# Token-mixer tables for 32 positions at a time in a one-core vision layer: two tables instead of three, kept in PSUM, and another order of ScalarE's work

## What was changed

- Tables are made for 32 positions (two blocks) at a time; there are eight such chunks instead of four.
- The tables "j" and "a" become one table "ja" of 12 powers, beside "p" of 16. The working tables (`tabs`) and `vj_a` lie in PSUM, `p_tab` (real and imaginary) in SBUF. One operation now often takes the real and the imaginary part.
- The angle products (position times power) are made by ScalarE with 28 scaled copies per chunk, a chunk ahead (`turns`), except for the first chunk; VectorE reduces all angles, GpSimd none.
- Exponentials are taken for chunk 0, and then once for all of the other 224 positions.
- Squares and the norm of w, in the set-up, move from VectorE to GpSimd; signs go into a fused operation.
- ScalarE moves out both halves of the last block before it takes sines; weights are rounded at blocks 2 to 11, and GpSimd takes their low parts one block later.

```diff
-HC = 64
+HC = 32
 HB = 16
...
-        GROUPS = ("j", "p", "a")
-        EXPS = {"j": list(range(NJ)), "p": [NJ * i for i in range(NI)], "a": [NI * NJ * a for a in range(NA)]}
+        WEIGHT_BLOCKS = range(2, 2 + NW)
+        GROUPS = ("ja", "p")
+        EXPS = {"ja": list(range(NJ)) + [NI * NJ * a for a in range(NA)], "p": [NJ * i for i in range(NI)]}
         COLS, total = {}, 0
         for name in GROUPS:
             COLS[name] = slice(total, total + HC * len(EXPS[name]))
             total += HC * len(EXPS[name])
-        FIRST_POWER = {"j": 0, "p": NJ, "a": NJ + NI}
+        FIRST_POWER = {"ja": 0, "p": NJ + NA}
...
-        pim = sb("pim", [P, 2, HC, NI])
-        vj_a = sb("vj_a", [P, 2, HC, NJ])
+        p_tab = sb("p_tab", [P, 2, 2, HC, NI])
         vj_b = sb("vj_b", [P, 2, HC, NJ])
-        turn = sb("turn", [P, total])
-        tab_a = sb("tab_a", [P, total])
-        tab_b = sb("tab_b", [P, total])
-        mag = sb("mag", [P, total])
+        turn = {name: sb(f"turn_{name}", [P, HC, len(EXPS[name])]) for name in GROUPS}
+        mag = {name: sb(f"mag_{name}", [P, SEQ, len(EXPS[name])]) for name in GROUPS}
...
-        pre = [ctx.enter_context(nc.psum_tensor(f"pre{i}", [P, HC, NI], F32)) for i in range(2)]
-        za = [ctx.enter_context(nc.psum_tensor(f"za{i}", [P, NB, 2, HB * NA], F32)) for i in range(2)]
+
+        tab_space = {name: ctx.enter_context(nc.psum_tensor(f"tab_{name}", [P, 2, 512], F32)) for name in GROUPS}
+        tabs = {name: tab_space[name][:, :, 0:HC * len(EXPS[name])].rearrange("q r (h e) -> q r h e", h=HC) for name in GROUPS}
+        vj_a = ctx.enter_context(nc.psum_tensor("vj_ps", [P, 2, HC, NJ], F32))
+        za = ctx.enter_context(nc.psum_tensor("za", [P, 2, NB, 2, HB * NA], F32))
...
+            pool.wait_ge(wim_ready, 1)
+            pool.tensor_tensor(w_sq, wim[:], wim[:], ALU.mult).then_inc(wi_squared, 1)
+            pool.wait_ge(steps_ready, 1)
+            pool.tensor_tensor(inv2, dtw[:, 1, :], dtw[:, 1, :], ALU.mult).then_inc(wr_squared, 1)
+            pool.wait_ge(wi_squared, 1)
+            pool.wait_ge(wr_squared, 1)
+            pool.tensor_tensor(inv2, inv2, w_sq, ALU.add).then_inc(norms_ready, 1)
 
...
                         vt2[:, n % 2, t * HE:(t + 1) * HE].rearrange("q h (i j) -> q h i j", i=NI),
-                        pim[:, n // NB % 2, h:h + HE, :].unsqueeze(3).to_broadcast([P, HE, NI, NJ]),
+                        p_tab[:, n // NB % 2, 1, h:h + HE, :].unsqueeze(3).to_broadcast([P, HE, NI, NJ]),
                         vj_b[:, n // NB % 2, h:h + HE, :].unsqueeze(2).to_broadcast([P, HE, NI, NJ]),
                         ALU.mult).then_inc(vt2_ready, 1)
-                if n % NB == 0 and n + NB < NBLK:
-                    angles(n // NB + 1, "j")
-                if n % NB and low < NW:
+                if n - 1 in WEIGHT_BLOCKS:
                     low_part(low)
                     low += 1
+            if NBLK - 1 in WEIGHT_BLOCKS:
+                low_part(low)
 
...
-            def magnitudes(chunk, name):
-                x = dre[:, chunk * HC:(chunk + 1) * HC]
-                table = group(mag, name)
+            def magnitudes(hs, name):
                 for e, power in enumerate(EXPS[name]):
-                    ins = act.activation(table[:, :, e], x, ACT.Exp, scale=float(power))
+                    ins = act.activation(mag[name][:, hs, e], dre[:, hs], ACT.Exp, scale=float(power))
                 ins.then_inc(exps_ready[name], 1)
 
+            def turns(chunk, name):
+                act.wait_ge(trig_ready[name], chunk)
+                for e, power in enumerate(EXPS[name]):
+                    ins = act.activation(turn[name][:, :, e], dimt[:, chunk * HC:(chunk + 1) * HC], ACT.Copy, scale=float(power))
+                ins.then_inc(turn_ready[name], 1)
+
             def trigonometry(chunk, name):
-                cols = COLS[name]
+                (ta, tb), t = (tabs[name][:, i] for i in range(2)), turn[name]
                 act.wait_ge(angle_ready[name], chunk + 1)
-                act.activation(tab_a[:, cols], turn[:, cols], ACT.Abs).then_inc(abs_ready[name], 1)
+                act.activation(ta, t[:], ACT.Abs).then_inc(abs_ready[name], 1)
                 if name == "p":
-                    act.activation(tab_b[:, cols], turn[:, cols], ACT.Sin, scale=-TURN)
+                    act.activation(tb, t[:], ACT.Sin, scale=-TURN)
                     act.wait_ge(abs_ready[name], chunk + 1)
-                    act.activation(tab_a[:, cols], tab_a[:, cols], ACT.Sin, scale=-TURN, bias=half_pi[:, 0:1]).then_inc(trig_ready[name], 1)
+                    act.activation(ta, ta, ACT.Sin, scale=-TURN, bias=half_pi[:, 0:1]).then_inc(trig_ready[name], 1)
                 else:
-                    act.activation(tab_b[lo, cols], turn[lo, cols], ACT.Sin, scale=TURN)
+                    act.activation(tb[lo], t[lo], ACT.Sin, scale=TURN)
                     act.wait_ge(abs_ready[name], chunk + 1)
-                    act.activation(tab_b[up, cols], tab_a[up, cols], ACT.Sin, scale=-TURN, bias=half_pi[up, 0:1]).then_inc(abs_read[name], 1)
-                    act.activation(tab_a[lo, cols], tab_a[lo, cols], ACT.Sin, scale=-TURN, bias=half_pi[lo, 0:1])
+                    act.activation(tb[up], ta[up], ACT.Sin, scale=-TURN, bias=half_pi[up, 0:1]).then_inc(abs_read[name], 1)
+                    act.activation(ta[lo], ta[lo], ACT.Sin, scale=-TURN, bias=half_pi[lo, 0:1])
                     act.wait_ge(abs_read[name], chunk + 1)
-                    act.activation(tab_a[up, cols], turn[up, cols], ACT.Sin, scale=-TURN).then_inc(trig_ready[name], 1)
+                    act.activation(ta[up], t[up], ACT.Sin, scale=-TURN).then_inc(trig_ready[name], 1)
 
...
-                magnitudes(0, name)
-            act.wait_ge(consts_ready, NEXP + 1)
+                magnitudes(slice(0, HC), name)
+            act.wait_ge(consts_ready, NEXP + 5)
             act.wait_ge(step_turn, 1)
-            act.activation(step_sc[:, 1, :], g_im[:], ACT.Sin, scale=-TURN)
-            act.activation(step_sc[:, 2, :], g_im[:], ACT.Sin, scale=-TURN / 2).then_inc(half_ready, 1)
+            act.activation(step_sc[:, 1, :], g_im[:, 0, :], ACT.Sin, scale=-TURN)
+            act.activation(step_sc[:, 2, :], g_im[:, 0, :], ACT.Sin, scale=-TURN / 2).then_inc(half_ready, 1)
             for name in GROUPS:
                 trigonometry(0, name)
...
-            for chunk in range(NCH):
-                first, more = chunk * NB, chunk + 1 < NCH
-                if more:
-                    act.wait_ge(scaled, 3 * (chunk + 1))
-                    magnitudes(chunk + 1, "j")
-                    magnitudes(chunk + 1, "a")
-                if chunk:
-                    move_out(first - 1, 0)
-                if more:
-                    magnitudes(chunk + 1, "p")
-                if chunk:
-                    move_out(first - 1, 1)
-                high_parts([3 * chunk])
-                if more:
-                    trigonometry(chunk + 1, "j")
-                move_out(first, 0)
-                if more:
-                    trigonometry(chunk + 1, "p")
-                move_out(first, 1)
-                if more:
-                    trigonometry(chunk + 1, "a")
-                move_out(first + 1, 0)
-                high_parts([3 * chunk + 1])
-                move_out(first + 1, 1)
-                high_parts([3 * chunk + 2])
-                move_out(first + 2, 0)
-                move_out(first + 2, 1)
+            for name in GROUPS:
+                turns(1, name)
+            for name in GROUPS:
+                magnitudes(slice(HC, SEQ), name)
+            high = 0
+            for n in range(NBLK):
+                chunk, more = n // NB, n // NB + 1 < NCH
+                if n:
+                    move_out(n - 1, 0)
+                    move_out(n - 1, 1)
+                if more and n % NB == 0:
+                    for name in GROUPS:
+                        trigonometry(chunk + 1, name)
+                if n in WEIGHT_BLOCKS:
+                    high_part(high)
+                    high += 1
+                if n % NB == 1 and chunk + 2 < NCH:
+                    for name in GROUPS:
+                        turns(chunk + 2, name)
...
+            def first_turns(name):
+                e0, ne = FIRST_POWER[name], len(EXPS[name])
+                link(dve.tensor_tensor(turn[name][:], dimt[:, 0:HC].unsqueeze(2).to_broadcast([P, HC, ne]),
+                                       powers[:, e0:e0 + ne].unsqueeze(1).to_broadcast([P, HC, ne]), ALU.mult))
 
             def reduce_angles(chunk, name):
-                e0, ne = FIRST_POWER[name], len(EXPS[name])
-                t, r = group(turn, name), group(tab_a, name)
-                hs = slice(chunk * HC, (chunk + 1) * HC)
-                link(dve.tensor_tensor(t, dimt[:, hs].unsqueeze(2).to_broadcast([P, HC, ne]),
```

(178 more changed lines are left out.)

## What the kernel has to compute

```python
dt = jnp.exp(log_dt)                                   # 256 rows
w = -jnp.exp(log_w_real) + 1j * w_imag                 # 256 x 64 modes
dtA = w * dt[:, None]
Cm = Cc * (jnp.exp(dtA) - 1.0) / w                     # Cc: 16 x 256 x 64
h = 2 * einsum('chn,hnl->chl', Cm, exp(dtA[:, :, None] * arange(512))).real
...
h = h + attention(layernorm(h), ...)
h = h + ffn(layernorm(h), ...)
```

## The kernel as it stood

| what | before |
|---|---|
| median time | 1712.99 us |
| the profiled execution's own time | 1714.05 us |
| its span | 1712.3 us |
| TensorE busy (matmul) | 1629.6 us, 95% |
| VectorE busy | 795.5 us, 46% |
| ScalarE busy | 723.1 us, 42% |
| GpSimd busy | 665.7 us, 39% |
| mixer's matmuls (L499): busy, idle before them | 119.1 us, 56.7 us |
| the last mixer eviction ends | 176.5 us |

### One profiled run, no edit

How to read it: one execution, slowest core, us unless ns; L and a number is a source line. 1 busy time by engine, 2 the same in 40 slices (tenths; PEclk the granted TensorE clock), 3 DMA queues, 4 the chain that set the end, 5 groups by cost and what they waited for, 6 DMA issues and landing times. The chain is left out here.

```text
span 1712.3 us, 32887 instructions
## 1 busy us (share of the span) xinstructions
PE 1629.6 (95%) x11552; PEld 1413.0 (83%) x11552; DVE 795.5 (46%) x2410; ACT 723.1 (42%) x2007; POOL 665.7 (39%) x895
## 2 busy tenths in 40 slices
PE   0889699999999999999999999999999999999998
PEld 0789688898998998898989878888888888888886
DVE  8997267666666666666667631212111111111111
ACT  5672255555555555555555632222222222222221
POOL 2886155544455545445554588202020201011110
PEclk9999899999999999999999999999999999999999
DMA  2343212222222222222222243201020102010100
GB/s 56 112 132 117 60 50 70 58 69 70 69 61 58 69 69 57 72 72 57 57 70 70 84 155 117 75 1 74 0 74 0 74 0 74 0 60 13 37 12 25
DMA packets 101413, 104.75 MB, mean 61 GB/s; under 512 B 17056, under 2 KB 75296, under 8 KB 101280
## 3 DMA queue, kind: packets, MB, share of 16 engines
q1 hardware_dynamic: 84000, 89.92, 17.0%
q10 hardware_dynamic: 17280, 13.11, 2.6%
HBM read 44.24 MB, written 33.55 MB: 45 GB/s over the span
## 5 line engine op out<-in xcount | busy, mean ns | idle before, releaser
L1227 DVE TENSOR_TENSOR wlo<-g_raw,whi 128x512 fp32r<-128x512 f32 x128 | 97.9, 765 | 544.0 <-ACT whi L1214 543.9
L1211 ACT ACTIVATE g_raw<-up_bank,b 128x512 f32<-128x512 f32 x128 | 88.4, 691 | 511.0 <-PE up_bank L584 510.7
L890 ACT ACTIVATE probs<-probs,neg_max 128x128 f32<-128x128 f32 (+1 forms) x512 | 228.3, 448 | 150.3 <-DVE neg_max L996 150.1
L809 POOL TENSOR_SCALAR probs<-probs,recips 128x128 f32<-128x128 f32 (+1 forms) x512 | 210.2, 427 | 185.0 <-DVE recips L1001 184.9
L1020 PE MATMUL shared<-xt_hi,whi 128*128 128x256 f32 x896 | 268.1, 299 | 1.6 <-DVE xt_lo L968 1.5
L1022 PE MATMUL shared<-xt_hi,wlo 128*128 128x256 f32 x896 | 250.8, 280 | 0.0
L1021 PE MATMUL shared<-xt_lo,whi 128*128 128x256 f32 x896 | 250.6, 280 | 0.0
L568 POOL TENSOR_TENSOR wlo<-h_sb,whi 128x512 fp32r<-128x512 f32 x14 | 18.0, 1308 | 407.1 <-ACT whi L574 407.1
L1020 PEld LDWEIGHTS shared<-xt_hi,whi 128*128 128x128 f32 x896 | 169.1, 189 | 6.4 <-issue 3.0
L499 PE MATMUL ypsum<-vt,wts 128*64 128x128 f32 x2048 | 119.1, 280 | 56.7 <-DVE wts L457 46.1
L1021 PEld LDWEIGHTS shared<-xt_lo,whi 128*128 128x128 f32 x896 | 169.6, 189 | 1.2
(11 more groups left out here) (180 smaller groups left out, 3559.8 us busy)
## 6 DMA issues: line engine op xcount, KB each, us to landing
q_t<-q_work SPq DMA_DIRECT2D x768, 32.0 KB, 1.9
mixed<-ystage SPq DMA_DIRECT2D x32, 256.0 KB, 2.4
h_dram<-h_sb SPq DMA_DIRECT2D x16, 512.0 KB, 3.0
x_dram<-x_t SPq DMA_DIRECT2D x16, 512.0 KB, 3.3
res<-h_dram SPq DMA_DIRECT2D x8, 1024.0 KB, 5.8
out<-res SPq DMA_DIRECT2D x32, 256.0 KB, 2.1
h_sb<-mixed ACTq DMA_DIRECT2D x30, 256.0 KB, 3.6
wraw<-weights ACTq DMA_DIRECT2D x10, 512.0 KB, 4.9
```

Of the source, the lines that this page charges most:

```text
L809: ins = pool.tensor_scalar(probs[:, n % RING, cols], probs[:, n % RING, cols], recips[:, n, t:t + 1], 1.0, ALU.mult, ALU.mult)
L890: ins = act.activation(probs[:, n % RING, cols], probs[:, n % RING, cols], ACT.Exp, bias=neg_max[:, n, t:t + 1], scale=-1.0, accum_out=sum ...
```

## Expected

VectorE was taken to bound the mixer while tables are made: 17.5 + 6 x 15.5 and 14.9 us end it at 158 to 159 us against 175.8; 15 of those 17 us counted, giving 1698 us, range 1691 to 1707.

## Measured

Faster: a run takes 1.1% less time than it did.

The changed kernel takes 1693.78 us (median of 4 runs, 1692.15 to 1696.01) against 1713.41 us before in the same comparison (4 runs). The ratio is 0.9889, with a 95% interval of 0.9877 to 0.9902: it is faster by 19.6 us.

What follows compares the result with a forecast made beforehand.

Steps and rivals of the forecast that it cites:

- VectorE is the bound while tables are made: Blocks beside table making: four take 35.5 us against 29.83 us of matmuls, as TensorE waits for VectorE's wts product.
- the mixer's end moves the time one for one: Mixer before attention: what its end moves, the time moves; end at 158 to 159 us against 175.8.
- A pair of blocks at 15.5 us instead of 17.7: VectorE, per 32 positions: 9.1 us of products plus an estimated 6.4 of tables, where tables took 8.6 before.
- to slow less: VectorE's changed table operations: mostly one operand in PSUM, expected to slow less than before; no size given.
- Some slowing stays: VectorE's table operations: some stay slowed, so 15 of the 17 us at the mixer's end are counted.
- Matmuls of the last two blocks at 14.9 us: Mixer's end on TensorE: two blocks of matmuls add 14.9 us after seven pairs.
- First wts product near 33 us: Set-up: halved tables and norm work given up bring VectorE's first wts product from 39.6 us to near 33.
- A once-only wait of 2 to 3 us behind the exponentials of 224 positions: ScalarE: exponentials hold it some 10 us ahead of the first sines and evictions, costing 2 to 3 us once.
- ScalarE just under VectorE at 14 us a pair: ScalarE per pair: angle copies of 4.5 us with sines, evictions and weights make 14 us, just under VectorE.
- The way to a slower kernel: ScalarE's order chains through VectorE's tables to TensorE: a pair takes 20 us, ending at 1724 us; slower given 0.05.
- The slowing as only a "part" of the old table work: Old tables and waits, 17.2 us per 64 positions: part is slowed operations, as pim at 2.03 us against 1.22.

## Afterwards

### Why the prediction was right

The kernel was forecast at 1698 us, range 1691 to 1707, and took 1693.8.

- **That VectorE is the bound while tables are made, and that the mixer's end moves the time one for one: right.** The matmuls of the mixer end 19.6 us earlier and the time fell by 19.6. With the angle products put back on VectorE alone, ScalarE lost 3.5 us of work per pair of blocks and the kernel still took 1713.1 us.
- **A pair of blocks at 15.5 us instead of 17.7: right, it is 15.2.** Table work was put at 6.4 us per 32 positions, by 0.15 us an operation and 1.04 ns an element from the set-up, and is 15.2 - 9.1 = 6.1. At the same price the old table work, 18 operations and 8960 elements per 64 positions, would be 12.0 us, or 6.0 per 32, where the prediction had read 8.6 from the trace. So the new operations were no cheaper by its own price, and its step from 8.6 to 6.4 already rested on the slowing going away, where it only expected operands in PSUM "to slow less".
- **"Some slowing stays", for which 2 of 17 us were taken off: wrong, none is seen.** Slowing means that VectorE's table operations are held, that is, last longer than in the set-up because an instruction of GpSimd runs beside them. The rounding and the difference of the p angles take 0.69 us each in the set-up and 0.68 and 0.69 in the mean later, beside GpSimd's work. The 2 us are about half of the 4 us by which the forecast was high. The rest is the mixer's end, 156.25 us where the sum gives about 158.4: mainly six pairs that are 0.3 us shorter each and last two blocks that are 0.7 shorter, against a start 0.9 later.
- **Matmuls of the last two blocks at 14.9 us: 14.2.** The price was half of the 29.83 us of four blocks before, read as work back to back; those began with 4 us at a granted clock of 0.62 and 0.53.
- **First wts product near 33 us: 33.9.** Against before, VectorE has 2.3 us less of angles, 2.1 less of norms and 2.6 less of scaling, and 1.3 more of small operations.
- **A once-only wait of 2 to 3 us behind the exponentials of 224 positions: 1.6 us** on VectorE.
- **ScalarE just under VectorE at 14 us a pair: it is 11.9 to 12.3 us** of 15.2, so it is not close to a bound. The 28 copies take 3.5 us, not 4.5.
- **The way to a slower kernel, a chain through ScalarE at 20 us a pair: it did not come.** After that one wait, VectorE never waited for a sine again.
- **The slowing as only a "part" of the old table work: too small a weight.** Unheld, the old operations take about 10.6 us per 64 positions (28.8 us for four blocks less 18.2 us of products, measured with GpSimd nearly silent), the new ones 12.2. The rewriting made table work itself longer by 1.6 us; what it removed was 7.0 us of holding.

The main cause of the result is that VectorE's table operations are no longer held by GpSimd's. The kernel before, with GpSimd's subtractions left out and its vt2 product cut to an eighth but with all its own table operations, took 1694.4 us instead of 1713.1. That is nearly the whole change's gain without its shorter set-up: four blocks took VectorE 28.8 us instead of 35.5, and TensorE's wait of some 3.4 us per four blocks for evictions went with it. The changed kernel with its tables put back in SBUF took 1725.6 us, and with only the angle products put back on VectorE 1713.1 us: both moves are needed. About half of the second loss is holding, the other half the products' own 1.23 us a pair. A smaller share of the holding, pim's 1.1 of 7.0 us, ended by the order of work: the p table is now scaled while GpSimd idles, and took 1.23 us with its tables in SBUF too. Leaving GpSimd's subtractions out of the kernel before made no difference (1711.4 us), since another product of GpSimd slid into their place; leaving them out of the changed kernel made none either (1694.6 us), where the table operations keep their set-up length beside them.

The Trainium skill (SBUF — State Buffer, Who interferes with whom) has the rule: VectorE contends with a GpSimd instruction that reads SBUF when it has two inputs in SBUF, and with GpSimd when it runs in its two-port mode; with at most one SBUF input outside that mode it does not. The traces agree: `pim<-tab_b,mag` with two SBUF inputs took 2.30 us beside GpSimd, and beside its vt2 product `turn_p<-tab_p,turn_p` took 2.34 with tab_p in SBUF and 0.69 with tab_p in PSUM. The one-input rounding of 256 elements, SBUF to SBUF, went from 0.29 to 1.24; in which mode it ran no trace names.

The set-up is the second source, 5.7 us, read from the traces alone. That evictions come ahead of sines was not tested by itself.

### What to carry to other kernels

Compare the same operation's length in a stretch where the other engines idle with its length in the steady loop; an engine that is busy all the time may be held inside its instructions, and then fewer operations are not the remedy. If GpSimd must work beside VectorE, let VectorE's operations have one operand in PSUM (where there is one input, the output), and give those that cannot to ScalarE. To test such a clash, silence all of the other engine's work: taking away one stream only lets the next one move in.

### What the runs showed that I had not expected

- GpSimd is held as well: its rounding of 512 elements took 1.48 us beside VectorE's angle work in the kernel before and 0.62 us where it ran beside VectorE's two products, each of which has an input in PSUM.
- A rounding of 512 elements takes VectorE 0.42 us with its output in SBUF, unheld, and 0.68 us with its output in PSUM. The changed kernel pays this and gains by it, since in SBUF the same operation took 1.67 us in the mean beside GpSimd.
- With less work GpSimd held single operations for longer: pim took 2.97 us with the subtractions gone and 2.30 with them, which fits the length of the vt2 products it then met (1.9 us against 1.3 of a subtraction), but was not tested by itself.
